# Attention heads in two half-height row tiles, with the gate work of a batch reordered

### What is the reference?

```python
# third layer: attention of 16 heads
Q = _split_heads(query @ W_q.T + b_q); K = ...; V = ...
scores = jnp.einsum('bhqd,bhkd->bhqk', Q, K) / jnp.sqrt(jnp.float32(D_K))
probs = jax.nn.softmax(scores, axis=-1)
attn = jnp.einsum('bhqk,bhkd->bhqd', probs, V)
attn = attn.transpose(0, 2, 1, 3).reshape(B, S, D_MODEL)
return attn @ W_o.T + b_o
...
# fourth layer: the state c (512 rows x 256) goes through the batches in order
ft = jax.nn.sigmoid(xt @ wf.T + c @ uf.T + bf)
it = jax.nn.sigmoid(xt @ wi.T + c @ ui.T + bi)
gt = jnp.tanh(xt @ wc.T + c @ uc.T + bc)
c = ft * c + it * gt
...
h = jnp.tanh(jnp.einsum('tbi,oi->tbo', x, wo) + c_final @ uo.T + bo)
```

### Which lines change?

Each head's operand stack shrinks to 48 rows of terms and 2 of shifts, and starts at partition 0 or 64, so that a tile holds two heads (`strip`). The lead becomes 30 steps. The long products run in halves of 64 rows, alternately for both halves of the output, each into its own bank. The gates of a batch come in the order i, g, f; the product of i and g moves to GpSimd, and the state update is split by columns. The row maxima are split into two parts as columns before their transpose, so that one copy makes the shift rows. Products on weights run at the start and in some steps of the beginning (`idle_products`). The hardware loop over batches is written out.

```diff
-STACK = 4 * DH
-FULL = 96
-ROWS = FULL + 2
-LEAD = 27
+LEAD = 30
+STRIP = 64
+TERM_ROWS = 3 * DH
+ROWS = TERM_ROWS + 2
+SHARED = {6: ("T3", 1), 8: ("M1", 0), 11: ("A1", 1), 22: ("M2", 0), 30: ("T0", 0), 34: ("X0", 1), 36: ("X1", 1),
+          40: ("M3", 0), 43: ("T1", 0), 47: ("A0", 0), 52: ("T2", 0), 55: ("M4", 0)}
+PIECES = {"O": ((1, 18), (1, 19), (1, 20), (1, 23)),
+          "H": ((2, 27), (2, 28), (2, 30), (2, 31)),
+          "i": ((1, 39), (1, 40), (1, 42), (1, 44), (1, 46), (1, 48), (1, 50), (1, 51)),
+          "g": ((1, 54), (1, 56), (1, 58), (1, 59), (1, 60), (1, 62), (1, 63), (2, 0)),
+          "f": ((2, 3), (2, 4), (2, 7), (2, 10), (2, 12), (2, 14))}
+BURST = 1
+END = 33
...
-    q_st = [sb(f"q_stack{g}", [P, GH, S], F32R) for g in range(NG)]
+    q_st = [sb(f"q_stack{g}", [P, GH // 2, S], F32R) for g in range(NG)]
...
+    def head_of(turn):
+        return turn % 4
+    def strip(head, rows):
+        return slice(STRIP * (head // 2), STRIP * (head // 2) + rows), head % 2
...
+                for j in range(2):
...
+                    sp.dma_start(flat(q_st, 0, 2 * DH), q).then_inc(stack_in[g], 16)
+                    sp.dma_start(flat(q_st, 2 * DH, DH), q[0:DH]).then_inc(stack_in[g], 16)
...
# VectorE: the split of the row maxima
+                    nc.vector.tensor_copy(max_parts[:, :, :, 0, :], whole).then_inc(s["split_done"], 1)
+                    dve.wait_ge(s["split_done"], 2 * group + 1)
+                    nc.vector.tensor_tensor(max_parts[:, :, :, 1, :], whole, max_parts[:, :, :, 0, :].bitcast(F32),
+                                            ALU.subtract).then_inc(s["split_done"], 1)
...
-                        nc.vector.tensor_tensor(shift_lo[:, :], shared[0:GH, :], shift_hi[:, :].bitcast(F32),
-                                                ALU.subtract).then_inc(s["shared_free"], 1)
...
# GpSimd: the product of the gates i and g
+                    steps.link(nc.gpsimd.tensor_tensor(gate["i"][:, :, :], gate["i"][:, :, :], gate["g"][:, :, :], ALU.mult))
+                    nc.gpsimd.tensor_tensor(gate["i"][:, :, :], gate["i"][:, :, :], gate["g"][:, :, :], ALU.add)\
+                        .then_inc(s["gated"], 1)
...
# TensorE: a piece of a long product
+                second = n >= pieces // 2
...
+                if n == pieces // 2:
+                    pe.wait_ge(s["half_full"], 2 * at)
+                from_ = size * (n - pieces // 2 * second)
+                for i in range(from_, from_ + size):
+                    for j in range(2):
+                        c = 1 - j if second else j
+                        rows = slice(STRIP * j, STRIP * (j + 1))
+                        stationary, moving, to = lists[c][i]
+                        last = nc.tensor.matmul(to, stationary[rows], moving[rows], start=(not second and i == 0),
+                                                stop=(second and i == len(lists[c]) - 1))
...
+            def idle_products(count):
+                for _ in range(count):
+                    for j in range(2):
+                        rows = slice(STRIP * j, STRIP * (j + 1))
+                        nc.tensor.matmul(long_banks[j][:, :], W[WF][rows, 0, 0, 0:P],
+                                         W[WI][rows, 0].rearrange("p k d -> p (k d)"), start=True, stop=True)
+            idle_products(FIRST_IDLE)
...
+                    at, slot = strip(head, ROWS)
+                    nc.tensor.matmul(s2[st % 2], k_st[g][at, slot, kc * P:(kc + 1) * P], q_st[g][at, slot, :],
                                      start=True, stop=True).then_inc(s["s2_full"], 1)
...
+                    at, slot = strip(head, TERM_ROWS)
+                    nc.tensor.matmul(s1[st % 2], q_st[g][at, slot, tile * P:(tile + 1) * P], k_st[g][at, slot, :],
                                      start=True, stop=True).then_inc(s["s1_full"], 1)
```

More of the change, by code:

```diff
@@ L1300, in shared_index @@
[L1300 to L1308, removed]
+LEAD = 30
+STRIP = 64
+TERM_ROWS = 3 * DH
+ROWS = TERM_ROWS + 2
+STACK_IN = 9 * 16
+SHARED = {6: ("T3", 1), 8: ("M1", 0), 11: ("A1", 1), 22: ("M2", 0), 30: ("T0", 0), 34: ("X0", 1), 36: ("X1", 1),
+          40: ("M3", 0), 43: ("T1", 0), 47: ("A0", 0), 52: ("T2", 0), 55: ("M4", 0)}
@@ new lines @@
+PIECES = {"O": ((1, 18), (1, 19), (1, 20), (1, 23)),
[4 rows of a table added]
+PIECE_AT = {st: (job, n, delta) for job, at in PIECES.items() for n, (delta, st) in enumerate(at)}
+TAKE_LONG = {52: ("i", 0, 1), 53: ("i", 1, 1), 1: ("g", 0, 2), 2: ("g", 1, 2), 15: ("f", 0, 2), 16: ("f", 1, 2),
+             32: ("H", 0, 2), 33: ("H", 1, 2)}
+BURST = 1
+OUT_AT = 3
+SPLIT = (1, 17, 33, 49)
+ADD = (24, 26)
+STATS, AGGREGATE, RSTD_AT, NORM = (27, 28), 29, 30, (32, 33)
+FORGET, UPDATE = (17, 21), (19, 23)
+PRODUCT_AT = 3
+CUT_ACT, CUT_POOL = (20, 24), (20, 24)
@@ new lines, with timeline, shared_job, shared_job_before @@
+CONST_AT = 8
+END = 33
+def timeline():
+    return [(st, b) for b in range(-1, B + 2) for st in range(STEPS)
+            if STEPS - LEAD <= STEPS * (b + 1) + st <= STEPS * (B + 2) + END]
+def shared_job(st, b):
+    if st not in SHARED:
+        return None
+    job, delta = SHARED[st]
+    if job[0] == "M":
+        n = NG * b + int(job[1])
+        return (job, n) if 0 <= n < NG * B and b < B else None
+    return (job, b - delta) if 0 <= b - delta < B else None
+def shared_job_before(st, b, steps):
+    return shared_job((st - steps) % STEPS, b - (st < steps))
@@ new lines, in long_piece @@
+def long_piece(st, b):
+    if st not in PIECE_AT:
+        return None
+    job, n, delta = PIECE_AT[st]
+    return (job, b - delta, n) if 0 <= b - delta < B else None
+SHARED_ORDER = [j for j in (shared_job(*t) for t in timeline()) if j]
+PARTED_ORDER = [j for j in SHARED_ORDER if j[0][0] in "AX"]
+M_JOBS = [j for j in SHARED_ORDER if j[0][0] == "M"]
+FIRST_LONG = next((b, st) for st, b in timeline() if long_piece(st, b))
+FIRST_IDLE = 24
+LONG_ORDER = [p[:2] for p in (long_piece(*t) for t in timeline()) if p and p[2] == 0]
@@ L1314, in heads @@
     c_parts = m["c_parts"]
-    q_st = [sb(f"q_stack{g}", [P, GH, S], F32R) for g in range(NG)]
-    k_st = [sb(f"k_stack{g}", [P, GH, S], F32R) for g in range(NG)]
+    q_st = [sb(f"q_stack{g}", [P, GH // 2, S], F32R) for g in range(NG)]
+    k_st = [sb(f"k_stack{g}", [P, GH // 2, S], F32R) for g in range(NG)]
     prob = sb("prob", [P, 2, GH, S])
@@ L1365, in attends @@
+    def strip(head, rows):
+        return slice(STRIP * (head // 2), STRIP * (head // 2) + rows), head % 2
     def attends(b):
-        return not isinstance(b, int) or 0 <= b < B
+        return 0 <= b < B
     def leads(st, b):
-        return not isinstance(b, int) or 0 <= STEPS * b + st + LEAD < STEPS * B
+        return 0 <= STEPS * b + st + LEAD < STEPS * B
     def exists(b):
[L1373 to L1411, removed]
+        return 0 <= b < B
@@ L1413, in heads, with apart, shared_bank, done @@
+    def apart(job):
+        return {"A1": 0, "X1": 1}.get(job[0]) if job[1] == B - 1 and job[0] != "M1" else None
+    def shared_bank(job):
+        return shared if apart(job) is None else s1[apart(job)]
+    def done(order, job):
+        return order.index(job) + 1
     with nc.Block() as block:
@@ L1431, in load, with flat @@
[L1431 to L1434, removed]
+                if n < NG:
+                    sp.wait_ge(s["zeroed_pool"], 2 * (n + 1))
+                for j in range(2):
+                    def flat(st, lo, rows):
+                        return st[g][STRIP * j + lo:STRIP * j + lo + rows, :, :].rearrange("p h s -> p (h s)").bitcast(F32)
+                    q = m["q_scr"][b:b + 1, :, :, GH * g + 2 * j:GH * g + 2 * j + 2].rearrange("o a d n s -> (o a d) (n s)")
+                    k = [m["k_scr"][b:b + 1, g, part, :, 2 * j:2 * j + 2].rearrange("o d n s -> (o d) (n s)")
+                         for part in range(2)]
+                    sp.dma_start(flat(q_st, 0, 2 * DH), q).then_inc(stack_in[g], 16)
+                    sp.dma_start(flat(q_st, 2 * DH, DH), q[0:DH]).then_inc(stack_in[g], 16)
+                    sp.dma_start(flat(k_st, 0, 2 * DH), k[0].unsqueeze(0).broadcast_to([2, DH, GH // 2 * S]))\
+                        .then_inc(stack_in[g], 16)
+                    sp.dma_start(flat(k_st, 2 * DH, DH), k[1]).then_inc(stack_in[g], 16)
@@ L1447, in shift @@
[L1447 to L1462, removed]
@@ L1464, in _, with shift @@
-            load(0, 0)
-            load_values(0, 0)
-            sp.dma_start(bo_row[:, :], A["L1_xattn_b_o"].partition_broadcast(P)).then_inc(s["bo_in"], 16)
+                sp.dma_start(values[:, g, :, :], m["v_scr"][b:b + 1, g].rearrange("o (t p) w -> p (o t) w", p=P))\
+                    .then_inc(stack_in[g], 16)
+            def shift(n):
+                sp.wait_ge(s["shared_free"], done(SHARED_ORDER, M_JOBS[n]))
+                for j in range(2):
+                    for r in range(2):
+                        row, at = STRIP * j + TERM_ROWS + r, 4 * j + 2 * r
```

(154 more changed lines are left out.)

344 lines of the change are left out of this document (108 added, 236 removed).

### What does the profiler show before the change?

One profiled execution on the slowest core, in us unless ns is written; L12 is line 12 of the kernel. 1 busy time (PEld: TensorE's weight loads), 2 busy tenths in 40 slices (PEclk: granted clock), 3 DMA queues, 4 the chain that ended last, 5 costly groups with the idle time before them and its releaser, 6 DMA issues. The chain is left out here.

```text
span 1224.8 us, 19414 instructions
## 1 busy us (share of the span) xinstructions
PE 1016.3 (83%) x5508; PEld 670.6 (55%) x5508; DVE 863.0 (70%) x1701; ACT 682.1 (56%) x1150; POOL 264.3 (22%) x291
## 2 busy tenths in 40 slices
PE   1799999993674775479999999999999999999780
PEld 0687778873232453134556566566565665655570
DVE  5578888887797685477776766867768677674326
ACT  4355555553787772036665666656656656566422
POOL 3114444444321442651000000100101001000013
PEclk9999999997897898569999999999999999999985
DMA  6633333330010134323231222222221313110016
GB/s 208 195 109 109 108 108 108 108 91 10 26 34 9 33 105 137 88 82 86 74 92 52 75 79 63 66 74 66 72 68 53 88 51 90 49 41 19 1 31 230
DMA packets 79694, 97.63 MB, mean 80 GB/s; under 512 B 39329, under 2 KB 60705, under 8 KB 75553
## 3 DMA queue, kind: packets, MB, share of 16 engines
q1 hardware_dynamic: 74208, 91.25, 24.9%
q10 hardware_dynamic: 5440, 5.83, 1.4%
HBM read 66.40 MB, written 30.15 MB: 79 GB/s over the span
## 5 line engine op out<-in xcount | busy, mean ns | idle before, releaser
L1576 DVE TENSOR_REDUCE heads_minus_max<-banks 128x1 f32<-128x512 f32 x512 | 342.2, 687 | 179.1 <-PE banks L1714 176.6
L1498 ACT ACTIVATE heads_prob<-banks 128x512 f32<-128x512 f32 x512 | 293.1, 595 | 193.9 <-PE banks L1702 183.6
L1714 PE MATMUL banks<-heads_k_stack,heads_q_stack 96*128 96x512 f32 x512 | 216.4, 428 | 30.4 <-DMA heads_k_stack<-k_scratch 26.1
L1702 PE MATMUL banks<-heads_q_stack,heads_k_stack 98*128 98x512 f32 x512 | 220.9, 433 | 8.2 <-DMA heads_q_stack<-heads_shift_lo 7.0
L1702 PEld LDWEIGHTS banks<-heads_q_stack,heads_k_stack 98*128 98x128 f32 x512 | 96.7, 189 | 120.5 <-ACT heads_prob L1498 93.0
L1727 PE MATMUL banks<-heads_prob,heads_values 128*32 128x512 f32 x1024 | 136.8, 606 | 1.2 <-ACT heads_prob L1498 0.4
L1714 PEld LDWEIGHTS banks<-heads_k_stack,heads_q_stack 96*128 96x128 f32 x512 | 100.3, 196 | 62.2 <-DMA heads_k_stack<-k_scratch 27.1
L1673 POOL TENSOR_TENSOR heads_var_eps<-heads_mv,heads_eps_c 128x4 f32<-128x4 f32 x8 | 1.6, 199 | 539.4 <-DVE heads_mv L1639 539.4
L1686 PE MATMUL banks<-heads_x_parts,weights 128*128 128x512 f32 x288 | 85.7, 409 | 2.6 <-DVE heads_x_parts L1595 2.6
L1686 PE MATMUL banks<-c_parts,weights 128*128 128x512 f32 x288 | 83.7, 403 | 0.0
L1686 PEld LDWEIGHTS banks<-heads_x_parts,weights 128*128 128x128 f32 x288 | 53.0, 192 | 25.0 <-ACT heads_gate_g L1532 5.9
(11 more groups left out here) (247 smaller groups left out, 1731.5 us busy)
## 6 DMA issues: line engine op xcount, KB each, us to landing
heads_q_stack<-q_scratch SPq DMA_DIRECT2D x64, 256.0 KB
heads_k_stack<-k_scratch SPq DMA_DIRECT2D x64, 256.0 KB
mask_in<-in_mask SPq DMA_DIRECT2D x8, 1024.0 KB, 5.6
k_scratch<-attend_k SPq DMA_DIRECT2D x64, 128.0 KB
v_scratch<-attend_v SPq DMA_DIRECT2D x32, 168.0 KB, 6.0
heads_values<-v_scratch SPq DMA_DIRECT2D x32, 168.0 KB, 12.6
ctx_in<-in_ctxT SPq DMA_DIRECT2D x8, 512.0 KB, 6.3
x<-in_x SPq DMA_DIRECT2D x8, 512.0 KB, 6.6
```

The costliest lines, as they stand in the source:

```text
L1498: nc.scalar.activation(prob[:, kc % 2, head, :], s2[st % 2], ACT.Exp, scale=0.25).then_inc(s["exp_done"], 1)
L1576: nc.vector.tensor_reduce(minus_max[:, ahead // 16 % 2, tile, head:head + 1], s1[st % 2], AX_X, ALU.max, negate=True).then_inc(s["max_done ...
L1702: nc.tensor.matmul(s2[st % 2], k_st[g][0:ROWS, head, kc * P:(kc + 1) * P], q_st[g][0:ROWS, head, :], start=True, stop=True).then_inc(s["s2 ...
L1714: nc.tensor.matmul(s1[st % 2], q_st[g][0:FULL, head, tile * P:(tile + 1) * P], k_st[g][0:FULL, head, :], start=True, stop=True).then_inc(s ...
```

### How fast was the old version?

| | before |
|---|---|
| median of 3 runs | 1228.0 us (1227.21 to 1230.53) |
| profiled execution | 1226.75 us, span 1224.8 us |
| TensorE busy | 1016.3 us (83%) |
| VectorE busy | 863.0 us (70%) |
| ScalarE busy | 682.1 us (56%) |
| GpSimd busy | 264.3 us (22%) |
| mean granted clock of TensorE | 0.938 |
| time that the score products of the heads begin | about 508 us |

### What was predicted before the run?

The prediction took TensorE to set the pace in the attention heads, not waiting for data. From 1228 us it took 118 - 25 - 20 + 15, about 90 to 100 us, giving 1132 us, range 1080 to 1192.

### Faster or slower?

Run time stayed within half a per cent, up by 0.43%.

| | before | after |
|---|---|---|
| median of 20 runs | 1228.8 us | 1234.8 us |
| ratio, 95% interval | | 1.0043 [1.0029, 1.0058] |
| profiled execution, span | 1226.75, 1224.8 us | 1234.64, 1231.8 us |
| first score product for an exponential | 534.5 us | 532.1 us |
| from it to the last one | 609.4 us | 610.4 us |

The change is a little slower. In the two profiled executions the batches take as long as before, and the tail after the last score product is 8.4 us longer.

A forecast was written before the change was run, and what follows sets the result against it.

The forecast's parts named there:

- The pair takes 0.24 us in place of 0.47, 118 us in all.: Attention heads: two score products of a step, in different array halves, stream together, saving 0.23 us over each of 512 steps.
- the 118 - 25 of the sum: Attention heads: 118 us saved by paired score products, less 25 us for steps holding neither a long piece nor a burst.
- Long products: no gain, no loss.: Long products in the attention heads: twice as many at half height, running two at a time, so their time stays.
- TensorE is not waiting for data, so what it saves arrives.: Attention heads: TensorE sets the pace, busy 195.91 of 200 us, issuing one 512-column product after another.
- 25 us for steps without a piece: About 18 of 64 steps a batch, without long piece or burst: row maximum (0.687 us) or exponential (0.595) limits; 25 us off.
- Changes of height: 20 us.: Half/full height switches at transposes and bursts may drain the array: 0.1 us for some 28 a batch, 20 us over 8.
- The idle products at the start return 15 us.: Start of the kernel: idle products may return some 15 us, a guess without a profile row.
- The sum.: Whole kernel: 118 - 25 - 20 + 15, given as about 90 to 100 us less, on 1228.
- The rival, halves that do not stream together,: Attention heads: score pairs cost as before, long products double, adding some 178 us, about 1405 us; chance of slower 0.13.

### Why was the prediction wrong?

**The main cause.** The paired score products won about what was forecast for them, 11.3 us a batch, and TensorE lost it again, for the largest part while it waited: 6.6 us a batch more than before. It runs its steps in the fixed order of the program, and the change also rewrote that order. In steps 34 to 39 of each batch the new order leads through a chain over three engines: normalize the rows, transpose their first half into the one shared bank, split that into two parts (which empties the bank), transpose the second half, split it, start the first gate product. The two transposes lie two steps apart, where they lay three steps and a burst apart before, and from one to the next the chain takes 3.4 us. TensorE waits in this stretch for 4.9 of the 7.8 us of waits in a batch, and then its clock is granted at half for 9.5 us on average. With all waits of this stretch taken away and all work kept (the gates are then computed from other numbers), the kernel took 1193.4 us in place of 1234.8, and a batch 74.0 us in place of 79.5. These 41 us are the largest part that a run shows of the 103 us between the forecast and the measurement.

The wait belongs to the new order more than to the speed of the pairs. With both score products of a step put into the same half, so that no pair is faster, the stretch still waits for 4.2 us a batch. With the transposes moved to later steps, the second of the two stood three steps after the first and did not wait for the bank; the next set, two steps after it, waited 1.7 us.

The Trainium skill, page "TensorE: Matmul & The Clock Gate", Part 3 (The mechanism), says that products start and end in program order. The trace agrees as far as score products and bursts that were ready stand behind the transpose that waits (2.15 us). Between the two halves of the array it does not agree: with both score products in one half, a product that comes later in the program and uses the other half started before the second score product in 217 of 482 steps, 0.25 us earlier as the median. Here the measurement decides.

Point by point:

- *The pair takes 0.24 us in place of 0.47, 118 us in all.* Right for one pair between half-height products: 0.24 us, with starts 0.01 us apart. Beside a burst it takes 0.34 us, where it took 0.57. Over a batch the score products fell from 34.9 to 23.6 us; times eight that is an estimate of 90 us, near the 118 - 25 of the sum. With both put into the same half, the kernel took 1357.2 us, 122 us more, part of it through a longer stretch at the lower clock.
- *Long products: no gain, no loss.* Right: 0.70 us for a piece, 0.69 before; 23.7 and 23.3 us a batch.
- *TensorE is not waiting for data, so what it saves arrives.* This step failed. It was true of the kernel before, with 1.2 us of waits a batch. The sum carried it over to a kernel with a new order of steps and priced no chain of dependent steps; it took off 25 us for steps without a piece, by the length of one row maximum. The waits grew by 6.6 us a batch, an estimate of 53 us over eight batches.
- *The clock* was no term of the sum. With products whose results nobody reads put before the waits, the granted clock stayed at 1.00 between 700 and 900 us and the kernel took 1217.1 us, 18 us less, though it waited or idled as long.
- *Changes of height: 20 us.* The size was fair, the place was not: a pair beside a burst took 0.1 us more before as well, and the price lies at the transposes. A set of them takes 0.58 us in place of 0.36, together 3.0 us a batch, an estimate of 24 us. With half-height transposes, which leave out the lower rows, the kernel took 1222.3 us, 12 us less. The Trainium skill, page "TensorEngine Tiling (Array Packing)", Tiling Modes, says that changing the tiling mode drains TensorE. The 0.2 us that a set grew by fit this; that they are a drain, no run shows.
- *The idle products at the start return 15 us.* No run takes them out. Up to the start of the third batch the changed kernel is 4.5 us ahead in all (668.5 against 673.0 us), pairs included.
- *The sum.* Its terms add up to 88 us, not 90 to 100; 1132 us needs 96.
- *The rival, halves that do not stream together,* did not happen. The range of 1080 to 1192 us was missed for another reason.

The normalization is not the cause by itself: without it the kernel took 1224.7 us, since the second transpose then waits for the shared bank in its place. Nor is it enough to place the transposes and gates some steps later: that took 1234.3 us, and a later transpose waited.

Why the result is slower and not just the same: in the two profiled executions it is the tail. After the last score product the changed kernel runs 89.3 us, the one before 81.0, and this is more than the whole difference of the spans (6.9 us). At that point it has the equivalent of 24 full-height products of 256 columns more to do, the state input of the batch before the last, which the new order puts later (about 3 us at 0.12 us each), and some 8 of 512 columns (2 us). This is read from the two traces; no run tested it.

What stays open: of the 15 us a batch that the pairs could save, 5.8 arrive even without the waits of this stretch, and 61 of the 103 us remain. The rest of a batch is in the score products and transposes (changes of height, steps that ScalarE or VectorE sets) and in 3.6 us of waits on gates and sums; only the transposes were tried. The first two batches together save 0.7 us there, although the sum counted their 128 steps in full, and the tail is 5.2 us longer than before.

### What carries over to other kernels?

When a change makes a full engine faster and also rewrites its fixed order of steps, look for the longest chain of dependent jobs in the new order. Compare the length of each link with the work that the order leaves the engine meanwhile: here 3.4 us against two pairs of 0.3 us each. Spread the whole chain, since moving its end alone only moves the wait to the next user of the same bank. A stall can also cost after it ends, when the clock falls: read the granted clock in windows of a few us, not as a mean over the stage.

### What was not expected of the hardware?

- TensorE's clock fell to 0.50 after a stretch with 1.31 us of products in 4 us, and stayed at that level for 10.2 us there, for 6.8 to 17.1 us in other batches. Products whose results nobody reads kept it at 1.00 and made the kernel 18 us faster.
- Two products of 512 columns in the two halves of the array took 0.23 us together when no change of height was next to them; in one half they started 0.23 us apart.
- Products in different halves did not keep the order of the program: with half-height transposes, in all 60 sets of transposes of five batches a later product in the other half started before the set's last products.
- The changed kernel scatters more than the one before (1226.5 to 1245.3 us against 1226.8 to 1231.4).
